# Attention and a quantized feed-forward on one core: what stands between the up and the down product

## The chip, the core and the metric

The kernel runs on one NeuronCore of a Trainium2 chip. Its engines work side by side, each through its own list of instructions: TensorE (PE in the rows; PEld is its weight load), VectorE (DVE), ScalarE (ACT), GpSimd (POOL) and SyncE (SP), which issues all the transfers spoken of here. They wait for each other by semaphores, named `s_...` in the code. The metric is the device time of one execution in microseconds (us), as the median of several. Most executions agree within 0.3%.

## The reference

`x` is 16 x 512 tokens of 512 values. First comes a cross attention to a context of 120 tokens, then this feed-forward on `x`, with 512 values in, 1536 in the middle and 512 out:

```python
x = x + _L0_xattn_ref(_layernorm(x), ctx, ctx, Wq, Wk, Wv, Wo)
x = x + _L0_ffn_ref(_layernorm(x), w_gate, w_up, w_down)

def act_qdq(x):                      # one scale for the whole tensor
    scale = jnp.maximum(jnp.max(jnp.abs(x)) / 32767.0, 1e-12)
    return jnp.clip(jnp.round(x / scale), -32768.0, 32767.0) * scale

def _L0_ffn_ref(x, w_gate, w_up, w_down):
    x = act_qdq(x)
    up = act_qdq(x @ lpbq_dequant(w_up).T)       # weights to 4 bits, by blocks of 32
    gate = act_qdq(x @ lpbq_dequant(w_gate).T)
    sig = fixed_qdq_u16(jax.nn.sigmoid(gate))    # round(65536 sig), at most 65535
    gate = act_qdq(gate * sig)
    o = act_qdq(gate * up)
    return o @ lpbq_dequant(w_down).T
```

Each `act_qdq` needs the largest absolute value of its whole input. So nothing of a stage behind it can be rounded to levels until every token has been through the stage ahead.

## The kernel before

The stages run one after the other: attention, gate, up, down. Levels are whole numbers up to 32767; as a pair of fp16 values (a high part and a low part that holds the rest) they go through TensorE in three matmuls per product.

In gate and in up there are 16 blocks `i` of 512 tokens and 12 groups `ot` of 128 middle values. One product is 12 matmuls into one PSUM bank. ScalarE copies the bank to `OB` (`act_evict`, L1629). Four groups make a chunk `m` (48 in all, 128 x 2048 values); VectorE takes its maximum and SyncE stores it. TensorE may be at most eight products ahead of ScalarE's copies (`pe_product` waits on `s_ev`).

Up interleaves the gate's second half. For chunk `m`, `act_gated` (L1814 to L1820) makes gate levels `GQ` of the stored gate values `GL`, then their sigmoid `SG` and its levels `SQ`. VectorE multiplies to `GS` and takes maxima, GpSimd multiplies by up's copy to `PR`, VectorE takes the maximum of that. SyncE's list (`sp_up`) stores the gate levels `gq_s`, loads the gate values two chunks ahead, stores up's chunk `up_s`, loads token levels `XB` once a block, and at the second group of block 0 turns the down weights by twelve transposing transfers into `WT0` (L1781). On the last chunk of up VectorE works group by group (L1856 to L1863), then reduces, GpSimd takes the maximum over the partitions (L1902), and VectorE makes the scales in `gm`.

Between up and down the largest value of the rounded product `gate * up` has to be found. `amf` holds a maximum of the unrounded product for each of 192 places of 512 columns (by `arf` over all partitions). In `dve_down` (L2176 on) VectorE marks those that may hold the largest, `ux` against a bound, and counts them, with their block and their group in the block (tables `ib` and `ik`, filled by GpSimd in `pool_gate`). The three sums go to `mi`, from which each engine loads them into registers (`count`, `one_sp`). Where just one place is left, `choose` takes the short arm: SyncE loads its two 128 x 512 pieces, ScalarE and VectorE compute their exact product (`look_act`, `look_dve`), `dve_chosen` takes the maximum, TensorE brings it to all partitions (`pe_down`), and VectorE makes the last scales. Else the long arm goes through the candidate chunks by nested branches; its code lies between the short arm and what comes after. This input takes the short arm.

Down multiplies chunk by chunk. For chunk `m`, ScalarE makes the sigmoid `SGd` and its levels `SQd` (`act_sigmoid`), VectorE `GSd` and up's levels `BQ` (`dve_gate_up`), ScalarE `AQ` (`act_levels`), VectorE the product `OQ` (`dve_product`), ScalarE its high part in `OH` (`act_high`), VectorE the low part (L2151). Chunk 0 goes in four quarters (`dve_first_product`, L2157 and L2163), and TensorE's first 48 matmuls follow it (`pe_first_rows`); the other chunks feed `pe_rows` (L2057). `dve_out` adds the residual `XRd` and SyncE stores the result.

The order of the work is the order in which the code is written; there is no planner. The functions that the change touches, with the lines of the profile:

Of the kernel before, what the change touches and what calls it, by code (L numbers as in the profile page):

```python
# [94 lines left out]
def build(nc, x, ctxt, wq, wk, wv, wo, w_gate, w_up, w_down, cosq, sinq, cosk, sink, eye, out, scr):  # L95
    x1_d, g_d, gq_d, up_d, xt_d, wt_d, sr_d = scr
    stack = ExitStack()
    with stack:
# [1393 lines left out]
        ib, ik = sbuf(stack, "ib", [128, 16, 12]), sbuf(stack, "ik", [128, 16, 12])  # L1492
# [239 lines left out]
        def pool_gate(e):  # L1732
            e.wait_ge(s_g, 4)
            for i in range(16):
                e.memset(pw[:, :, i:i + 1], float(2 ** i))
                e.memset(ib[:, i, :], float(i))
            for i in range(12):
                t = e.memset(ik[:, :, i:i + 1], float(i))
            t.then_inc(s_pw, 1)
            for t in range(NJ):  # L1740
                k, m = job(t)
                if k is not None:
                    e.wait_ge(s_wh, k + 1)
# [28 lines left out]
        def sp_up(e):  # L1772
            for i in range(B):
                for ot in range(NO):
                    m = 3 * i + ot // 4
                    if ot == 0 and i + 1 < B:
                        sp_load_levels(e, i + 1)
                    if ot == 1 and i == 0:
                        e.wait_ge(s_mm, 12 * B)
                        for t in range(NO):  # L1780
                            e.dma_start_transpose(WT0[:, t, :, :, :].rearrange("p a k o -> p (a k) o"),  # L1781
                                                  wt_d[2, t].rearrange("o a i -> o (a i)")).then_inc(s_wtd, 16)
                    a = ot // 2 if m == 0 and ot in (0, 2) else m + 1 if m and ot % 4 == 0 and m + 1 < NC else None
# [124 lines left out]
        WD = WT0.rearrange("p (r c) a k o -> p r c a k o", r=4)  # L1908
        AQ, BQ = sbufs(st, "AQ", 2, [128, 2048], I16), sbufs(st, "BQ", 2, [128, 2048], I16)
        SGd, SQd = sbuf(st, "SGd", [128, 2048]), sbuf(st, "SQd", [128, 2048], I32)  # L1910
        GSd = sbuf(st, "GSd", [128, 2048])
        OQ = sbufs(st, "OQ", 2, [128, 2048], I16)
        OH = sbufs(st, "OH", 2, [128, 2, NO, 512], FP16)
        XRd, Y = sbufs(st, "XRd", 2, [128, 4, 512]), sbufs(st, "Y", 2, [128, 4, 512])
        ux = sbuf(st, "ux", [128, 196])
        um = sbuf(st, "um", [128, 3, 192])
# [9 lines left out]

        def tiles(m):

            return m + 4


        def count(e, name):

            e.wait_ge(s_cand, 8)
            regs[name] = [e.alloc_register(f"m{name}{k}") for k in range(3)] + [e.alloc_register(f"b{name}"), e.alloc_register(f"n{name}")]
            e.reg_load(regs[name][4], mi[0:1, 0:1])

        def one_sp(e):
            rb, rk = e.alloc_register("rb"), e.alloc_register("rk")
            e.reg_load(rb, mi[0:1, 1:2])  # L1940
            e.reg_load(rk, mi[0:1, 2:3])
# [55 lines left out]
        def choose(e, name, one, look, sem_, inc_, finish=None):  # L1997
# [4 lines left out]
            with e.Else():  # L2002
                e.wait_ge(s_cand, 13)
# [7 lines left out]
        def dve_chosen(e):  # L2011
# [73 lines left out]
        def act_sigmoid(e, m):  # L2085
            e.wait_ge(s_al[m % 3], 16 * (m // 3 + 1))
            if m >= 1:
                e.wait_ge(s_dsq, 2 * m)
            e.activation(SGd[:], AL[m % 3], ACT.Sigmoid, scale=gm[:, 2:3]).then_inc(s_dsq, 1)
            e.wait_ge(s_dsq, 2 * m + 1)  # L2090
            if m >= 1:
                e.wait_ge(s_dgs, m)
            e.activation(SQd[:], SGd[:], ACT.Copy, scale=65536.0).then_inc(s_dsq, 1)  # L2093
# [19 lines left out]
        def act_down(e):  # L2113
            e.wait_ge(s_g, 15)
            act_sigmoid(e, 0)
# [4 lines left out]
            act_sigmoid(e, 1)  # L2120
            for m in range(1, NC):
                act_levels(e, m)
                if m + 1 < NC:
                    act_sigmoid(e, m + 1)
                act_high(e, m)

        def dve_gate_up(e, m):
# [4 lines left out]
            e.scalar_tensor_tensor(GSd[:], SQd[:], 65535.0, AL[m % 3], ALU.min, ALU.mult).then_inc(s_dgs, 1)  # L2132
# [43 lines left out]
        def dve_down(e):  # L2176
# [121 lines left out]
```

## Time and profile before

| what | us |
|---|---|
| median of 3 runs (lowest, highest) | 2372.98 (2372.72, 2377.24) |
| the profiled execution, as a whole | 2381.01 |
| its span, first to last instruction | 2378.9 |
| TensorE busy in it | 2245.7 (94%) |
| VectorE, ScalarE, GpSimd busy | 1679.1, 1284.7, 703.6 |

Gate's matmuls start at 838.6, up's at 1338.8; up's end at 1841.8 and the last of down at 2373.7. The granted clock of TensorE was 0.981 of full speed over the span. Times in the rows count from the start of the span. A row's bracket says how long its engine had been idle and for whom it waited.

### The profile page before, as it was taken

How to read it: one execution, taken by the hardware profiler on the slowest of the kernel's cores; microseconds unless marked ns; L12 is line 12 of the kernel's file. 1: busy time of each engine (PE TensorE's matmuls, PEld its weight loads, DVE VectorE, ACT ScalarE, POOL GpSimd, SP SyncE). 2: the span in 40 equal slices, each digit the busy share in tenths (PEclk: the TensorE clock that was granted, in tenths of full speed). 3: DMA queues.
4: the chain of work that ended last, by engine and by line, in shares of the span. 5: the costliest groups of instructions: out<-in, count | busy, mean ns of one | idle time of the engine just before them, and what ended most of it. 6: DMA issues, size and time to landing. Idle time of an engine off the chain costs nothing. (4 is left out here: it accounts for less than half of the span.)

```text
span 2378.9 us, 32353 instructions
## 1 busy us (share of the span) xinstructions
PE 2245.7 (94%) x12869; PEld 1013.1 (43%) x12869; DVE 1679.1 (71%) x1702; ACT 1284.7 (54%) x1195; POOL 703.6 (30%) x493
## 2 busy tenths in 40 slices
PE   5898999989998899999999999999999599999999
PEld 3443444434443344444444444444444244444444
DVE  6555888788876657545543489888888777777774
ACT  3345554545443223222322588778876677777772
POOL 3454666656654311000100155444444000000000
PEclk9899999999999999999999999999999799999999
DMA  6333565555667558778875798777777465555552
GB/s 189 91 105 111 170 175 165 163 168 168 183 155 164 136 175 258 256 250 263 264 244 182 217 369 299 286 282 283 283 287 286 160 243 214 211 211 213 215 228 88
DMA packets 286712, 500.20 MB, mean 210 GB/s; under 512 B 187500, under 2 KB 189804, under 8 KB 249692
## 3 DMA queue, kind: packets, MB, share of 16 engines
q1 hardware_dynamic: 286556, 498.09, 64.1%
q8 instruction: 101, 1.65, 0.3%
q14 instruction: 55, 0.45, 0.1%
HBM read 247.75 MB, written 186.58 MB: 183 GB/s over the span
## 5 line engine op out<-in xcount | busy, mean ns | idle before, releaser
L1609 PE MATMUL banks<-XB,WT 128*128 128x512 f16 x2304 | 499.0, 380 | 4.0 <-ACT OB L1629 4.0
L1609 PE MATMUL banks<-XB,W 128*128 128x512 f16 x2304 | 500.4, 381 | 2.3 <-ACT XB L1635 2.3
L2057 PE MATMUL banks<-W,OH 128*128 128x512 f16 x2256 | 489.4, 380 | 7.1 <-DVE OH L2151 7.1
L1629 ACT ACTIVATE OB<-banks,uns 128x512 f32<-128x512 f32 x384 | 255.1, 684 | 394.5 <-PE banks L1609 389.2
L1609 PEld LDWEIGHTS banks<-XB,WT 128*128 128x128 f16 x2304 | 225.7, 98 | 277.2 <-ACT OB L1629 4.4
L1609 PEld LDWEIGHTS banks<-XB,W 128*128 128x128 f16 x2304 | 226.0, 98 | 276.2 <-issue 5.3
L2057 PEld LDWEIGHTS banks<-W,OH 128*128 128x128 f16 x2256 | 221.2, 98 | 275.3 <-DVE OH L2151 7.6
L1891 POOL TENSOR_TENSOR PR<-GS,OB 128x2048 f32<-128x2048 f32 x46 | 221.0, 4805 | 262.6 <-ACT OB L1629 242.2
L1718 DVE TENSOR_REDUCE amx<-OB 128x1 f32<-128x2048 f32 x48 | 109.7, 2285 | 239.2 <-ACT OB L1629 239.2
L922 ACT ACTIVATE P<-banks 120x2048 f32<-120x2048 f32 x60 | 112.3, 1872 | 154.0 <-PE banks L652 153.9
L721 PE MATMUL banks<-XC,AH 128*128 128x512 f16 x768 | 181.5, 388 | 3.9 <-POOL AH L1419 3.9
L1262 DVE TENSOR_REDUCE MX<-banks 128x16 f32<-128x1920 f32 x64 | 137.6, 2150 | 59.3 <-PE banks L688 51.9
L670 PE MATMUL banks<-XD,WQ 128*128 128x512 f16 x768 | 177.0, 380 | 1.9 <-ACT QE L943 0.8
L1855 DVE TENSOR_REDUCE amf<-PR 128x4 f32<-128x2048 f32 x47 | 107.5, 2286 | 49.7 <-POOL PR L1891 49.2
L2111 ACT ACTIVATE OH<-OQ 128x2048 f16<-128x2048 int16 x47 | 89.5, 1904 | 95.9 <-DVE OQ L2146 94.9
L1389 POOL TENSOR_TENSOR QW<-QW,sq 128x512 f32<-128x512 f32 x64 | 86.9, 1358 | 146.4 <-DMA QW<-QE 146.4
L2174 DVE SCALAR_TENSOR_TENSOR Y<-banks,gm,XRd 128x512 f32<-128x512 f32 x64 | 46.3, 745 | 118.8 <-PE banks L2057 118.8
L2132 DVE SCALAR_TENSOR_TENSOR GSd<-SQd,XD 128x2048 f32<-128x2048 int32 x48 | 109.9, 2289 | 18.6 <-ACT SQd L2093 18.6
L1837 DVE SCALAR_TENSOR_TENSOR GS<-SQ,GQ 128x2048 f32<-128x2048 int32 x48 | 109.5, 2282 | 18.1 <-ACT SQ L1820 18.1
L670 PEld LDWEIGHTS banks<-XD,WQ 128*128 128x128 f16 x768 | 70.1, 98 | 113.8 <-issue 34.3
L721 PEld LDWEIGHTS banks<-XC,AH 128*128 128x128 f16 x768 | 72.7, 99 | 92.0 <-issue 13.8
L1839 DVE TENSOR_REDUCE amg<-GS 128x1 f32<-128x2048 f32 x48 | 109.7, 2286 | 1.7
(266 smaller groups left out, 2928.8 us busy)
## 6 DMA issues: line engine op xcount, KB each, us to landing
g_s<-OB SPq DMA_DIRECT2D x48, 1024.0 KB, 5.9
GL<-g_s SPq DMA_DIRECT2D x48, 1024.0 KB, 8.2
up_s<-OB SPq DMA_DIRECT2D x48, 1024.0 KB, 4.9
XA<-up_s SPq DMA_DIRECT2D x32, 1024.0 KB, 9.4
gq_s<-GQ SPq DMA_DIRECT2D x48, 512.0 KB, 5.2
XD<-gq_s SPq DMA_DIRECT2D x48, 512.0 KB, 6.7
XA<-in_x SPq DMA_DIRECT2D x16, 1024.0 KB, 7.7
QW<-QE SPq DMA_DIRECT2D x128, 128.0 KB, 2.9
```

The lines of the kernel that those rows point to most:

```text
L670: t = e.matmul(BQ_.rearrange("p (j t) -> p j t", j=4), WQ[:, a, k, c * 128:(c + 1) * 128], XT[b % 2][:, xa, :, k, :], start=(n == 0 and k ...
L721: t = e.matmul(o_bank(u), AH[b % 2][:, a, k, j * 128:(j + 1) * 128], WO[:, wa, k, :], start=(n == 0), stop=(n == 11))
L922: e.activation(P[0:SK], PB[0:SK, 0:4, :], ACT.Exp, scale=SM_SCALE).then_inc(s_p, 1)
L1262: e.tensor_reduce(MX[:, :, :, mc].rearrange("p j g -> p g j"), PB[:, 0:4, 0:4 * SK].rearrange("p g (j s) -> p g j s", j=4), AX.X, ALU.max) ...
L1609: t = e.matmul(pk[:].rearrange("p (j t) -> p j t", j=4), WT[w][:, ot, wa, kk, :], XB[i % 2][:, xa, :, kk, :], start=(kk == 0 and wa == 0 a ...
L1629: e.activation(OB[n % 3][:, r, :], bank[(k + 4) % 8][:], ACT.Copy, scale=uns[:, 12 * w + ot:12 * w + ot + 1]).then_inc(s_ev, 1)
L1718: e.tensor_reduce(amx[:, m:m + 1], flat(OB[m % 3][:]), AX.X, ALU.max, apply_absolute_value=True).then_inc(s_gr, 1)
L1837: e.scalar_tensor_tensor(GS[m % 2][:], SQ[m % 2][:], 65535.0, GQ[m % 2][:], ALU.min, ALU.mult).then_inc(s_gs, 1)
L1839: e.tensor_reduce(amg[:, m:m + 1], GS[m % 2][:], AX.X, ALU.max, apply_absolute_value=True).then_inc(s_gsm, 1)
L1891: e.tensor_tensor(PR[:], GS[m % 2][:].rearrange("p (a t) -> p a t", a=4), OB[(NC + m) % 3][:], ALU.mult).then_inc(s_pr, 1)
L2057: t = e.matmul(pk[:].rearrange("p (r n) -> p r n", r=4), OH[i % 2][:, a, ot, j * 128:(j + 1) * 128], WD[:, :, c, wa, o4, :], start=(ot == ...
L2132: e.scalar_tensor_tensor(GSd[:], SQd[:], 65535.0, AL[m % 3], ALU.min, ALU.mult).then_inc(s_dgs, 1)
```

## The change

It has five parts.

1. ScalarE makes the sigmoids of down's chunks 0 and 1 and their levels among up's last copies. `act_sigmoid` is cut in two for that; the levels of chunk 1 go to `XRd[0]` instead of `SQd`.
2. The three sums of the search become one word: each place has the weight 1 + 256 block + 4096 group, and one VectorE operation compares, multiplies and adds up. Registers take it apart. GpSimd fills the new table with 192 memsets of one column.
3. VectorE's products of chunks 1 to 5 move from behind the branch into it (into both arms, by `dve_chosen`).
4. The down weights are turned one a chunk, behind the store of up's chunks 0 to 11.
5. Some down buffers change places, and SyncE's load of the first residual waits for chunk 1's `GSd`.

```diff
@@ pool_gate
             for i in range(16):
                 e.memset(pw[:, :, i:i + 1], float(2 ** i))
-                e.memset(ib[:, i, :], float(i))
-            for i in range(12):
-                t = e.memset(ik[:, :, i:i + 1], float(i))
+                for k in range(12):
+                    t = e.memset(ib[:, i, k:k + 1], 1.0 + 256.0 * i + 4096.0 * k)
             t.then_inc(s_pw, 1)
@@ sp_up
-                    if ot == 1 and i == 0:
-                        e.wait_ge(s_mm, 12 * B)
-                        for t in range(NO):
-                            e.dma_start_transpose(WT0[:, t, :, :, :].rearrange("p a k o -> p (a k) o"),
-                                                  wt_d[2, t].rearrange("o a i -> o (a i)")).then_inc(s_wtd, 16)
...
                         e.dma_start(chunk(up_d, m), flat(OB[n % 3][:])).then_inc(s_ob[n % 3], 16)
+                        if m < NO:
+                            e.dma_start_transpose(WT0[:, m, :, :, :].rearrange("p a k o -> p (a k) o"),
+                                                  wt_d[2, m].rearrange("o a i -> o (a i)")).then_inc(s_wtd, 16)
@@ act_up
                     act_evict(e, 1, i, ot)
+                    if i == B - 1 and ot == 7:
+                        act_sigmoid(e, 0)
+                    if i == B - 1 and ot == 8:
+                        act_sigmoid_levels(e, 0)
+                    if i == B - 1 and ot == 9:
+                        act_sigmoid(e, 1)
+            act_sigmoid_levels(e, 1)
@@ count, one_sp
-            e.reg_load(regs[name][4], mi[0:1, 0:1])
+            e.reg_load(r[5], mi[0:1, 0:1])
+            e.reg_alu(r[4], r[5], 255, ALU.bitwise_and)
...
-            e.reg_load(rb, mi[0:1, 1:2])
-            e.reg_load(rk, mi[0:1, 2:3])
+            e.reg_alu(rb, regs["sp"][5], 8, ALU.logical_shift_right)
+            e.reg_alu(rb, rb, 15, ALU.bitwise_and)
+            e.reg_alu(rk, regs["sp"][5], 12, ALU.logical_shift_right)
@@ dve_chosen
             dve_first_product(e)
+            dve_gate_up(e, 1)
+            for m in range(1, 6):
+                dve_product(e, m)
@@ sp_down
                 elif i == 1:
                     e.wait_ge(s_lv, 5 * NC)
+                else:
+                    e.wait_ge(s_dgs, 2)
                 e.dma_start(XRd[i % 2][:], x1_d[i]).then_inc(s_dxr[i % 2], 16)
@@ act_down
             e.wait_ge(s_g, 15)
-            act_sigmoid(e, 0)
             count(e, "act")
             choose(e, "act", one_act, look_act, s_la, 2)
             act_levels(e, 0)
             act_high(e, 0)
-            act_sigmoid(e, 1)
@@ dve_gate_up
-            e.scalar_tensor_tensor(GSd[:], SQd[:], 65535.0, AL[m % 3], ALU.min, ALU.mult).then_inc(s_dgs, 1)
+            e.scalar_tensor_tensor(GSd[:], sqd(m), 65535.0, AL[m % 3], ALU.min, ALU.mult).then_inc(s_dgs, 1)
@@ dve_down
-            e.tensor_scalar(um[:, 0, :], ux[:, 0:192], ux[:, 193:194], None, ALU.is_ge).then_inc(s_cand, 1)
+            e.scalar_tensor_tensor(um[:], ux[:, 0:192], ux[:, 193:194], ib[:].rearrange("p a b -> p (a b)"),
+                                   ALU.is_ge, ALU.mult, accum_out=ms[:, 0:1]).then_inc(s_cand, 1)
             e.wait_ge(s_cand, 4)
-            e.tensor_tensor(um[:, 1, :], um[:, 0, :], ib[:].rearrange("p a b -> p (a b)"), ALU.mult).then_inc(s_cand, 1)
-            e.tensor_tensor(um[:, 2, :], um[:, 0, :], ik[:].rearrange("p a b -> p (a b)"), ALU.mult).then_inc(s_cand, 1)
-            e.wait_ge(s_cand, 6)
-            e.tensor_reduce(ms[:, 0:3], um[:], AX.X, ALU.add).then_inc(s_cand, 1)
-            e.wait_ge(s_cand, 7)
-            e.tensor_copy(mi[:, 0:3], ms[:, 0:3]).then_inc(s_cand, 1)
+            e.tensor_copy(mi[:, 0:1], ms[:, 0:1]).then_inc(s_cand, 1)
...
             choose(e, "dve", one_dve, look_dve, s_lv, 5, dve_chosen)
-            dve_gate_up(e, 1)
-            for m in range(1, 6):
-                dve_product(e, m)
```

SyncE at the start of up, before: `XB` are token levels, `gq_s` the stored gate levels, `GL` the gate values, `W` the down weights, `up_s` up's stored chunks.

```order
L1756 DMA XB<-xt_s 128x4096
L1786 DMA gq_s<-GQ 128x2048
L1762 DMA GL<-g_s 128x2048
L1781 DMA_TRANSPOSE W<-wt_s 128x8x128 x12
L1786 DMA gq_s<-GQ 128x2048
L1762 DMA GL<-g_s 128x2048
L1792 DMA up_s<-OB 128x2048
```

The same place now:

```order
L1755 DMA XB<-xt_s 128x4096
L1780 DMA gq_s<-GQ 128x2048
L1761 DMA GL<-g_s 128x2048
L1780 DMA gq_s<-GQ 128x2048
L1761 DMA GL<-g_s 128x2048
L1786 DMA up_s<-OB 128x2048
L1788 DMA_TRANSPOSE W<-wt_s 128x8x128
L1780 DMA gq_s<-GQ 128x2048
```

The twelve transposes stood ahead of the second gate level store and of the gate load behind it; now one stands behind each of up's first twelve stores.

ScalarE from up's last two chunks to the branch, before: `OB` are up's copies, `SGd` and `SQd` the sigmoid of down's chunk and its levels, `mi` the word of the search.

```order
L1629 ACTIVATE OB<-banks,uns 128x512 x8
L2089 ACTIVATE SGd<-XD,gm 128x2048
L2093 ACTIVATE SQd<-SGd 128x2048
L1936 TENSOR_LOAD mi
L1998 COMPARE_AND_BRANCH
L1964 ACTIVATE XRd<-OH,gm 128x512
```

The same place now:

```order
L1629 ACTIVATE OB<-banks,uns 128x512 x4
L2110 ACTIVATE SGd<-XD,gm 128x2048
L1629 ACTIVATE OB<-banks,uns 128x512
L2120 ACTIVATE SQd<-SGd 128x2048
L1629 ACTIVATE OB<-banks,uns 128x512
L2110 ACTIVATE SGd<-XD,gm 128x2048
L1629 ACTIVATE OB<-banks,uns 128x512 x2
L2120 ACTIVATE XRd<-SGd 128x2048
L1947 TENSOR_LOAD mi
L1948 REGISTER_ALU
L2011 COMPARE_AND_BRANCH
L1977 ACTIVATE XRd<-OH,gm 128x512
```

Two sigmoids and the first levels moved ahead of copies of the last chunk, the second levels behind the last copy.

VectorE at the end of chunk 0 in the short arm, before: `OQ` is the product, `OH` its parts.

```order
L2163 SCALAR_TENSOR_TENSOR OQ<-AQ,gm,BQ 128x512
L2157 TENSOR_TENSOR OH<-OQ,OH 128x512 x2
L1998 UNCONDITIONAL_BRANCH
L2005 TENSOR_LOAD mi x3
L1987 REGISTER_ALU
```

The same place now, with `GSd` the gate's product and `BQ` up's levels of chunks 1 and 2:

```order
L2189 SCALAR_TENSOR_TENSOR OQ<-AQ,gm,BQ 128x512
L2183 TENSOR_TENSOR OH<-OQ,OH 128x512 x2
L2158 SCALAR_TENSOR_TENSOR GSd<-XRd,XD 128x2048
L2162 TENSOR_SCALAR BQ<-XA,gm 128x2048
L2172 SCALAR_TENSOR_TENSOR OQ<-AQ,gm,BQ 128x2048
L2158 SCALAR_TENSOR_TENSOR GSd<-SQd,XD 128x2048
L2162 TENSOR_SCALAR BQ<-XC,gm 128x2048
L2177 TENSOR_TENSOR OH<-OQ,OH 128x2048
```

In before the jump over the long arm came right behind chunk 0; now chunk 1 follows and the jump comes behind chunk 5.

## Rows read from the trace of the kernel before

**Rows 1.** Chain of waits, last part: start us, us, what.

```profile
1884.36 489.37 PE banks L2057 x2256
```

**Rows 2.** Windows: stretch, length, busy us (and count) by engine, PEclk, DMA share, GB/s.

```profile
1380.36:1384.31 3.95, 0.00 (x0) 0.00 (x0) 0.59 (x1) 3.92 (x4) 0.00 (x0) 0.94 1.01 424
1384.31:1387.26 2.95, 2.95 (x8) 1.04 (x9) 2.92 (x2) 2.95 (x4) 1.19 (x1) 0.51 0.99 415
...
1877.22:1884.36 7.14, 0.01 (x1) 0.00 (x1) 5.66 (x5) 6.55 (x5) 0.00 (x0) 0.85 0.50 193
1884.36:1889.01 4.65, 4.65 (x11) 1.64 (x12) 3.34 (x2) 4.62 (x3) 0.00 (x0) 0.50 0.95 372
1889.01:2373.73 484.72, 484.71 (x2246) 219.57 (x2244) 351.52 (x244) 342.28 (x179) 0.00 (x0) 1.00 0.53 204
```

**Rows 3.** Timeline, start of up: start us, us, engine, line, what [idle <- for whom].

```profile
1346.09 21.43 SPq L1781 DMA_TRANSPOSE W<-wt_s  x12
...
1351.51 2.00 ACT L1814 ACTIVATE GQ<-GL,gm 128x2048 int16<-128x2048 f32 x1
...
1368.24 0.38 SPq L1762 DMA_DIRECT2D GL<-g_s  x1
...
1377.71 2.00 ACT L1814 ACTIVATE GQ<-GL,gm 128x2048 int16<-128x2048 f32 x1 [10.88 <-DMA GL<-g_s]
```

**Rows 4.** Timeline, SyncE in the gate stage.

```profile
1051.55 3.40 SPq L1583 DMA_TRANSPOSE WT<-wt_s  x1
```

**Rows 5.** Windows, gate stage with one transpose a chunk, and up without.

```profile
1040.00:1060.00 20.00, 20.00 (x94) 9.11 (x93) 5.89 (x9) 5.50 (x8) 0.00 (x0) 1.00 0.92 281
...
1430.00:1800.00 370.00, 370.00 (x1716) 167.76 (x1715) 323.57 (x146) 297.38 (x250) 165.71 (x36) 1.00 0.80 289
```

**Rows 6.** Timeline, up's last chunk.

```profile
1839.20 0.69 ACT L1629 ACTIVATE OB<-banks,uns 128x512 f32<-128x512 f32 x1 [1.90 <-PE banks L1609]
...
1841.79 0.68 DVE L1858 TENSOR_REDUCE amu<-OB 128x1 f32<-128x512 f32 x1
```

**Rows 7.** Timeline, from the scales to the exact product.

```profile
1848.26 2.00 ACT L2089 ACTIVATE SGd<-XD,gm 128x2048 f32<-128x2048 int16 x1 [5.78 <-DVE gm L1883]
...
1849.25 0.32 DVE L2186 TENSOR_SCALAR um<-ux 128x192 f32<-128x192 f32 x1
1849.60 0.36 DVE L2188 TENSOR_TENSOR um<-um,ib 128x192 f32<-128x192 f32 x1
...
1851.05 0.17 DVE L2193 CAST mi<-ms 128x3 int32<-128x3 f32 x1
...
1852.77 0.36 SPq L1945 DMA_DIRECT2D OH<-gq_s  x1
...
1856.11 0.72 ACT L1964 ACTIVATE XRd<-OH,gm 128x512 f32<-128x512 int16 x1 [3.91 <-SPq L1948]
...
1857.60 0.69 DVE L1972 SCALAR_TENSOR_TENSOR Y<-Y,OH 128x512 f32<-128x512 int32 x1 [1.75 <-ACTq L1952]
...
1860.07 2.00 ACT L2099 ACTIVATE AQ<-GSd,gm 128x2048 int16<-128x2048 f32 x1 [2.58 <-issue]
```

**Rows 8.** Timeline, VectorE between chunk 0 and chunk 1.

```profile
1867.65 0.43 DVE L2157 TENSOR_TENSOR OH<-OQ,OH 128x512 f16<-128x512 int16 x1 [0.36 <-ACT OH L2106]
...
1871.49 2.29 DVE L2132 SCALAR_TENSOR_TENSOR GSd<-SQd,XD 128x2048 f32<-128x2048 int32 x1 [3.41 <-ACT SQd L2093]
```

**Rows 9.** Timeline, VectorE, low part of chunk 6.

```profile
1925.30 1.22 DVE L2151 TENSOR_TENSOR OH<-OQ,OH 128x2048 f16<-128x2048 int16 x1
```

**Rows 10.** Timeline, start of gate: GpSimd and VectorE.

```profile
838.22 0.58 POOL L1738 MEMSET ik<- 128x16 f32 x12
...
863.68 1.16 POOL L1744 TENSOR_TENSOR PR<-SG,PR 128x512 f16<-128x512 f32 x1 [24.88 <-ACT PR L1645]
...
838.44 0.42 DVE L1668 TENSOR_TENSOR XB<-XD,XB 128x512 f16<-128x512 int16 x1
839.45 0.41 DVE L1668 TENSOR_TENSOR XB<-XD,XB 128x512 f16<-128x512 int16 x1
```

More of the change, by code:

```diff
@@ L1491, in build @@
         pw = sbuf(stack, "pw", [128, 3, 16])
-        ib, ik = sbuf(stack, "ib", [128, 16, 12]), sbuf(stack, "ik", [128, 16, 12])
+        ib = sbuf(stack, "ib", [128, 16, 12])
         amf, arf = sbuf(stack, "amf", [128, 194]), sbuf(stack, "arf", [128, 194])
@@ L1909, in build @@
         AQ, BQ = sbufs(st, "AQ", 2, [128, 2048], I16), sbufs(st, "BQ", 2, [128, 2048], I16)
-        SGd, SQd = sbuf(st, "SGd", [128, 2048]), sbuf(st, "SQd", [128, 2048], I32)
+        OQ = sbufs(st, "OQ", 2, [128, 2048], I16)
         GSd = sbuf(st, "GSd", [128, 2048])
-        OQ = sbufs(st, "OQ", 2, [128, 2048], I16)
         OH = sbufs(st, "OH", 2, [128, 2, NO, 512], FP16)
+        SQd, SGd = sbuf(st, "SQd", [128, 2048], I32), sbuf(st, "SGd", [128, 2048])
         XRd, Y = sbufs(st, "XRd", 2, [128, 4, 512]), sbufs(st, "Y", 2, [128, 4, 512])
         ux = sbuf(st, "ux", [128, 196])
-        um = sbuf(st, "um", [128, 3, 192])
+        um = sbuf(st, "um", [128, 192])
         uc = sbuf(st, "uc", [128, 2, 48])
@@ L1925, in build, with sqd @@
         regs = {}
+        def sqd(m):
+            return flat(XRd[0][:]).bitcast(I32) if m == 1 else SQd[:]
         def tiles(m):
@@ L1932, in count @@
         def count(e, name):
-            e.wait_ge(s_cand, 8)
-            regs[name] = [e.alloc_register(f"m{name}{k}") for k in range(3)] + [e.alloc_register(f"b{name}"), e.alloc_register(f"n{name}")]
-            e.reg_load(regs[name][4], mi[0:1, 0:1])
+            e.wait_ge(s_cand, 5)
+            regs[name] = [e.alloc_register(f"m{name}{k}") for k in range(3)] + [e.alloc_register(f"{w}{name}") for w in "bnc"]
+            r = regs[name]
+            e.reg_load(r[5], mi[0:1, 0:1])
+            e.reg_alu(r[4], r[5], 255, ALU.bitwise_and)
         def one_sp(e):
             rb, rk = e.alloc_register("rb"), e.alloc_register("rk")
-            e.reg_load(rb, mi[0:1, 1:2])
-            e.reg_load(rk, mi[0:1, 2:3])
+            e.reg_alu(rb, regs["sp"][5], 8, ALU.logical_shift_right)
+            e.reg_alu(rb, rb, 15, ALU.bitwise_and)
+            e.reg_alu(rk, regs["sp"][5], 12, ALU.logical_shift_right)
             vb = e.snap(rb, min_val=0, max_val=15)
@@ L2002, in choose @@
             with e.Else():
-                e.wait_ge(s_cand, 13)
+                e.wait_ge(s_cand, 10)
                 for k in range(3):
@@ L2088, in act_sigmoid, with act_sigmoid_levels @@
                 e.wait_ge(s_dsq, 2 * m)
+            else:
+                e.wait_ge(s_sq, 2 * NC)
             e.activation(SGd[:], AL[m % 3], ACT.Sigmoid, scale=gm[:, 2:3]).then_inc(s_dsq, 1)
+        def act_sigmoid_levels(e, m):
             e.wait_ge(s_dsq, 2 * m + 1)
-            if m >= 1:
+            if m >= 2:
                 e.wait_ge(s_dgs, m)
-            e.activation(SQd[:], SGd[:], ACT.Copy, scale=65536.0).then_inc(s_dsq, 1)
+            else:
+                e.wait_ge(s_gs, NC)
+                e.wait_ge(s_gqd[0], 16 * (NC // 2))
+                e.wait_ge(s_gqd[1], 16 * (NC // 2))
+            e.activation(sqd(m), SGd[:], ACT.Copy, scale=65536.0).then_inc(s_dsq, 1)
         def act_levels(e, m):
@@ L2124, in act_down @@
                     act_sigmoid(e, m + 1)
+                    act_sigmoid_levels(e, m + 1)
                 act_high(e, m)
@@ L2185, in dve_down @@
             e.wait_ge(s_cand, 3)
-            e.tensor_scalar(um[:, 0, :], ux[:, 0:192], ux[:, 193:194], None, ALU.is_ge).then_inc(s_cand, 1)
+            e.scalar_tensor_tensor(um[:], ux[:, 0:192], ux[:, 193:194], ib[:].rearrange("p a b -> p (a b)"),
+                                   ALU.is_ge, ALU.mult, accum_out=ms[:, 0:1]).then_inc(s_cand, 1)
             e.wait_ge(s_cand, 4)
-            e.tensor_tensor(um[:, 1, :], um[:, 0, :], ib[:].rearrange("p a b -> p (a b)"), ALU.mult).then_inc(s_cand, 1)
-            e.tensor_tensor(um[:, 2, :], um[:, 0, :], ik[:].rearrange("p a b -> p (a b)"), ALU.mult).then_inc(s_cand, 1)
-            e.wait_ge(s_cand, 6)
-            e.tensor_reduce(ms[:, 0:3], um[:], AX.X, ALU.add).then_inc(s_cand, 1)
-            e.wait_ge(s_cand, 7)
-            e.tensor_copy(mi[:, 0:3], ms[:, 0:3]).then_inc(s_cand, 1)
+            e.tensor_copy(mi[:, 0:1], ms[:, 0:1]).then_inc(s_cand, 1)
             e.memset(amx[:], 0.0).then_inc(s_cand, 1)
             e.tensor_reduce(uc[:, 0, :], ux[:, 0:192].rearrange("p (c r) -> p c r", r=4), AX.X, ALU.max).then_inc(s_cand, 1)
-            e.wait_ge(s_cand, 10)
+            e.wait_ge(s_cand, 7)
             e.scalar_tensor_tensor(uc[:, 1, :], uc[:, 0, :], ux[:, 193:194], pw[:].rearrange("p a b -> p (a b)"),
                                    ALU.is_ge, ALU.mult).then_inc(s_cand, 1)
-            e.wait_ge(s_cand, 11)
+            e.wait_ge(s_cand, 8)
             e.tensor_reduce(ms[:, 3:6], uc[:, 1, :].rearrange("p (a b) -> p a b", a=3), AX.X, ALU.add).then_inc(s_cand, 1)
-            e.wait_ge(s_cand, 12)
+            e.wait_ge(s_cand, 9)
             e.tensor_copy(mi[:, 3:6], ms[:, 3:6]).then_inc(s_cand, 1)
```

## The prediction, made before the changed kernel was run

> **What bounds the kernel.** I read the chain of waits first. It ends in one unbroken piece of 489.37 us of down matmuls, L2057, from 1884.36 [rows 1]: from there on TensorE alone sets the end. So I asked the windows where TensorE stands still or runs slow before that. The first place is early in up: no matmul for 3.95 us, then 8 in 2.95 us at a granted clock of 0.51, the 1.2 GHz level [rows 2]. The second is between up and down: after the first 48 down matmuls it is idle for 7.14 us, and then 11 matmuls take 4.65 us at clock 0.50 [rows 2]. At the full clock a matmul costs 484.72 / 2246 = 0.2158 us [rows 2]. The kernel gets shorter only if one of these stretches does. All terms are differences against the profiled execution: span 2378.9, 2381.01 us as a whole, 8.03 above the median 2372.98 of the runs shown. I carry the difference over to the median unchanged.
>
> **Transposes one a chunk.** In before, the twelve transposes of the down weights hold SyncE's queue for 21.43 us from 1346.09. The load of chunk 3's gate values stands behind them and is issued at 1368.24. ScalarE idles 10.88 us for it until 1377.71, and TensorE its 3.95 us for ScalarE's copies [rows 2, 3]. The slow 2.95 us follow: from the first to the eighth start seven intervals, which take 7 x 0.2158 = 1.51 us at full clock, so the fall costs 1.44. In after only chunk 1's store of gate levels stands ahead of that load; ScalarE has these levels at 1353.51 (1351.51 + 2.00) [rows 3], so the load goes out at about 1354. Even with the 9.5 us that it took in before (1368.24 to 1377.71) it lands at 1363.5, ahead of 1366.83 (1377.71 less 10.88), where ScalarE wants it. What ends last there is then TensorE itself. Gain 3.95 + 1.44 = 5.39 us.
>
> Each transpose now stands behind the store of up's chunk and ahead of the next chunk's level store and gate load. One costs 21.43 / 12 = 1.79 us of queue in a row of twelve; in the gate stage, where the other weights are already turned one a chunk, one held the queue 3.40 us [rows 4]. A gate load has two chunks (20.7 us) less ScalarE's first pass (2.0 us) from issue to use; with 9.5 to land and 3.4 of delay about 6 us are left. On the transfer engines a chunk without a transpose keeps a share of 0.80 of 10.36 us busy, 8.3 us; with 1.79 it is 10.1, just under the chunk. The nearest row with both loads, the gate stage, shows a share of 0.92 with TensorE busy 20.00 of 20.00 us at clock 1.00 [rows 5]. I take 0 for the cost; without that cover it is up to one stall of 5.39, the whole gain.
>
> **Sigmoid among up's copies.** Ahead of the last chunk's first three copies ScalarE gets a sigmoid, a level pass and another sigmoid, 2.00 us each by the sigmoid's row [rows 7]. The gap between copies is 1.90 us [rows 6], so the copies slip by 0.1, 0.2 and 0.3 us; the fourth has nothing new ahead of it. VectorE takes them late: the third, done at 1839.89 (1839.20 + 0.69), it begins to read at 1841.79 [rows 6], 1.9 us later. Cost 0. Without the cover it would be 0.3. In before ScalarE ran the first sigmoid at 1848.26 beside VectorE's search [rows 7]; taking it away from there gains nothing by itself, since the search was later.
>
> **Search in one word.** From 1849.25 VectorE does a compare (0.32), two products (0.36 each), a reduction and a conversion that ends at 1851.22 (1851.05 + 0.17): 1.97 us [rows 7]. In after one operation on 192 elements with its sum, then the conversion. The sum in the same operation does not occur in this trace: from below it costs as the product, 0.36, from above as product and compare together, 0.68. I take 0.42, nearer the product since it reads the same two tensors; with 0.04 and the conversion's 0.17 it ends at 1849.88, 1.34 us earlier (bounds 1.1 and 1.4).
>
> SyncE then needs 1.55 us from the conversion's end to the first issue at 1852.77 [rows 7]. Two of its three register loads become three register operations. Neither is shown alone. The 1.55 hold three loads, a branch and the address work; in five equal parts two loads are 0.62. The operation between the two issues took some 0.15, so three cost 0.45. I take a gain of 0.2, with bounds from a loss of 0.4 to a gain of 0.9. [...]
>
> So the candidate's two pieces, ScalarE's 1856.11 and VectorE's 1857.60 [rows 7] come 1.55 us earlier. VectorE must be there too: its preparation of chunk 0 starts where its search ends, 1.34 earlier, and of the 1.75 us that it waited for ScalarE [rows 7] only 0.2 must go. ScalarE's levels of chunk 0 follow its leaving the branch, 2.58 us behind its last pass, at 1860.07 [rows 7]; they move with it. The reduction, the two tiny matmuls and the first rows move as a block: 1.55 us.
>
> **Five chunks inside VectorE's branch.** In before VectorE ended the last low part of chunk 0 at 1868.08 (1867.65 + 0.43) and began chunk 1 at 1871.49, released by ScalarE's level pass [rows 8]. That pass stood behind chunk 0's high parts. In after it was done at the end of up, and no jump lies between. Chunk 1 starts at once: 1871.49 - 1868.08 - 0.03 = 3.38 us. All behind it, the levels, the product and the low part of chunk 1, up to the matmuls at 1884.36 [rows 1], keeps its order and moves by 1.55 + 3.38 = 4.93. The first rows end 1.55 earlier, so TensorE's gap shrinks from 7.14 to 3.76 us. Of the slow matmuls I expect as many as behind the 3.95 us of up [rows 2]: loss 1.44 instead of 4.65 - 11 x 0.2158 = 2.28, a gain of 0.84 (bounds 0 and 2.28).
>
> The jump over the untaken arm now comes after chunk 5. ScalarE's own cost 2.58 us [rows 7]. The cover: chunk 6's low part began at 1925.30 [rows 9], while TensorE came to chunk 6 at about 1884.36 + 2.28 + 5 x 10.36 = 1938.4; 12 us of stock, of which the jump takes 2.6. The trade rests on the page's rule too: the Trainium skill (Runtime: NRT & Kernel Launch, Instruction fetch mechanics) says that instructions are fetched ahead in straight line only and that a taken jump to a far target stalls. The 2.58 us agree with it, and by it the stall isn't gone, only moved under cover.
>
> **Small edits.** GpSimd gets 192 small memsets in place of 28: at 0.58 / 12 = 0.05 us each some 8 us more, from 838.8 (838.22 + 0.58) to 847; its next work is at 863.68 after 24.88 us idle [rows 10]. Cost 0. VectorE's first low parts run beside them now: the one that overlapped the memsets in before took 0.42 us, as those later did (0.41) [rows 10]. If they doubled, three of them would put at most 1.3 us on the first gate matmuls. The Trainium skill (GPSIMD Engine Reference, Key points) says that GpSimd shares its SBUF interfaces with VectorE and contends with VectorE's instructions of two SBUF inputs, as these are; the row shows no contention, so I stay at 0. SyncE's new wait ahead of the first residual load has nothing urgent behind it: loads of later pairs already waited for more.
>
> **Sum.** 5.39 + 1.55 + 3.38 + 0.84 = 11.16. Profiled: 2381.01 - 11.16 = 2369.9. Median: 2361.8 us.
>
> **Rivals.**
> 1. The stall in up stays: transfers are so full (10.1 of 10.36 us) that a gate load is late once all the same. For it: the share of 0.97. Against: 6 us of slack and the gate stage. Only 5.77 is gained: 2367.2.
> 2. The moved jump or fetch isn't covered, or VectorE stalls as long inside the longer arm, by the page's rule above: 2.6 less, 2364.4. For it: ScalarE's 2.58; against: straight code, 12 us of stock.
> 3. The early sigmoid doesn't help, because something else holds chunk 1 (its loads, ScalarE's exit): 3.38 + 0.84 stay away, 2366.0. Against: the order of the code puts the loads of its pairs in up.
> 4. Slower: the transposes make the gate loads late again and again in the first twelve chunks. Each time TensorE stops, the clock falls, and 5.39 us go, as before [rows 2]. From three stalls on (one in place of the old, two new) it loses: -5.77 + 10.78 = +5.0, 2378.0. It decides where a load takes over about 15 us to land.
>
> **Chances.** Forecast 0.63 (its own range 2359.5 to 2364), rival 1 0.11, rival 2 0.10, rival 3 0.06, rival 4 0.05, mixtures near no change 0.05. Within 0.2% (4.7 us, what a measurement here can tell from nothing) lie the mixtures alone: 0.05. Faster 0.63 + 0.11 + 0.10 + 0.06 = 0.90, slower 0.05. The range takes in rivals 1 to 3 and the bounds of search and clock: 2359 to 2367.5.
>
> **What would show it.** Right: no idle time of TensorE in up after its first matmul, SyncE's transposes alone in twelve places, ScalarE's sigmoids between the last copies, VectorE's chunk 1 directly behind chunk 0's last low part, and some 4 us idle before L2057's successor. Wrong: a wait of ScalarE for gate loads in up, an idle VectorE behind chunk 0, or any gap in the down matmuls.

## The result and the profile after

The changed kernel takes 2363.56 us (median of 5 runs, 2362.97 to 2365.88); the kernel before took 2377.24 beside it (5 runs, 2372.72 to 2379.45). The ratio is 0.9953, 95% interval 0.9941 to 0.9964: 11.2 us less, between 8.6 and 14.0. The forecast was 11.16 less, 2361.8; the measured time lies in its range.

The two profiled executions differ by more, 2381.01 and 2363.16. 4.30 us of that lie ahead of up: VectorE's last reduction of the gate stage starts at 1342.01 before and at 1337.71 after, and 3.8 of them are there before the gate stage begins, in code that the change leaves alone. In the traces of the eleven runs below the same reduction starts anywhere from 1334.94 to 1346.40. So I compare the traces from that reduction on, by differences between marks (us):

| stretch | before | after | change | forecast |
|---|---|---|---|---|
| that reduction to the maximum over partitions (L1902, now L1907) | 504.05 | 498.48 | -5.57 | -5.39 |
| from there to the search's converted word | 5.16 | 3.80 | -1.36 | -1.34 |
| word to the issue of the candidate's first piece | 1.55 | 1.25 | -0.30 | -0.20 |
| issue to VectorE's first pass over the pieces | 4.83 | 4.63 | -0.20 | 0 |
| that pass to the end of chunk 0's last low part | 10.48 | 10.48 | 0 | 0 |
| from there to the start of chunk 1 | 3.41 | -0.08 | -3.49 | -3.38 |
| start of chunk 1 to the other down matmuls | 12.87 | 12.86 | 0 | 0 |
| these matmuls | 489.37 | 487.11 | -2.26 | -0.84 |
| all, with the last output pass | 1032.50 | 1019.31 | -13.19 | -11.16 |

The end of the chain of waits after the change (start us, us, what; it answers to [rows 1]):

```profile
1869.13 487.11 PE banks L2075 x2256
```

Windows after (columns as in [rows 2]): the first twelve chunks of up and the rest of it, the first rows, the gap, and the start of the other matmuls.

```profile
1335.75:1460.00 124.25, 124.25 (x577) 56.37 (x576) 109.00 (x53) 106.53 (x89) 61.96 (x13) 1.00 0.92 324
...
1460.00:1800.00 340.00, 340.00 (x1577) 154.10 (x1575) 293.96 (x132) 274.00 (x230) 149.80 (x33) 1.00 0.79 290
...
1853.26:1865.55 12.29, 12.28 (x48) 5.00 (x48) 9.57 (x10) 8.71 (x7) 0.00 (x0) 0.85 0.37 130
1865.55:1869.13 3.58, 0.00 (x0) 0.00 (x0) 3.58 (x4) 3.02 (x3) 0.00 (x0) 1.00 0.01 2
1869.13:1873.78 4.65, 4.64 (x22) 2.15 (x23) 3.34 (x2) 4.62 (x3) 0.00 (x0) 1.00 0.94 344
```

TensorE is busy through the whole start of up, with the transfer engines at 0.92 instead of the rest's 0.79. The gap is 3.58 us. Behind it 22 matmuls start in the 4.65 us in which 11 did before [rows 2]: the clock did not fall.

The timeline at the start of up (it answers to [rows 3]):

```profile
1349.67 0.38 SPq L1761 DMA_DIRECT2D GL<-g_s  x1
...
1354.74 2.05 SPq L1788 DMA_TRANSPOSE W<-wt_s  x1
...
1357.52 0.44 SPq L1761 DMA_DIRECT2D GL<-g_s  x1
...
1362.39 2.02 ACT L1811 ACTIVATE GQ<-GL,gm 128x2048 int16<-128x2048 f32 x1
```

The load of chunk 3 goes out at 1349.67, and the pass over it at 1362.39 shows no wait, where it waited 10.88 us. A transpose holds the queue 2.0 us in the median (1.7 to 3.2, twelve of them).

The timeline of up's last chunk (it answers to [rows 6]):

```profile
1822.16 1.99 ACT L2110 ACTIVATE SGd<-XD,gm 128x2048 f32<-128x2048 int16 x1
...
1825.65 1.91 ACT L2120 ACTIVATE SQd<-SGd 128x2048 int32<-128x2048 f32 x1 [0.80 <-DMA gq_s<-GQ]
...
1829.93 0.68 ACT L1629 ACTIVATE OB<-banks,uns 128x512 f32<-128x512 f32 x1
...
1831.92 0.67 DVE L1863 TENSOR_REDUCE amu<-OB 128x1 f32<-128x512 f32 x1
```

The level pass waited 0.80 us for the store of the gate levels whose place it takes, a wait that the forecast did not price; still the third copy ends at 1830.61, 1.3 us before VectorE reads it.

The timeline from the search to the exact product (it answers to [rows 7]):

```profile
1839.38 0.42 DVE L2212 SCALAR_TENSOR_TENSOR um<-ux,ib 128x192 f32<-128x192 f32 x1
1839.72 0.08 DVE L2212 DVE_READ_ACCUMULATOR um<-ux,ib 128x1 f32 x1
1839.84 0.15 DVE L2215 CAST mi<-ms 128x1 int32<-128x1 f32 x1
...
1841.24 0.37 SPq L1958 DMA_DIRECT2D OH<-gq_s  x1
...
1845.87 0.69 DVE L1985 SCALAR_TENSOR_TENSOR Y<-Y,OH 128x512 f32<-128x512 int32 x1 [1.34 <-ACTq L1965]
...
1848.63 2.00 ACT L2126 ACTIVATE AQ<-GSd,gm 128x2048 int16<-128x2048 f32 x1 [2.87 <-issue]
```

The sum within the operation shows as an instruction of its own, 0.08 us, behind 0.42.

VectorE between chunk 0 and chunk 1 (it answers to [rows 8]):

```profile
1855.92 0.43 DVE L2183 TENSOR_TENSOR OH<-OQ,OH 128x512 f16<-128x512 int16 x1 [0.36 <-ACT OH L2133]
1856.27 2.28 DVE L2158 SCALAR_TENSOR_TENSOR GSd<-XRd,XD 128x2048 f32<-128x2048 int32 x1
```

Chunk 1 follows with no wait at all.

### The profile page after: what moved, and what is told of

Same layout as the page of the kernel before. It is cut to its first block and busy times, and to the rows that moved or that the text cites. A ratio compares the mean times of both kernels' runs of the same rounds, so it can differ in the third digit from the quotient of the medians.

```text
span 2361.4 us, 32522 instructions
## 1 busy us (share of the span) xinstructions
PE 2244.5 (95%) x12869; PEld 1011.8 (43%) x12869; DVE 1674.1 (71%) x1700; ACT 1284.8 (54%) x1195; POOL 708.7 (30%) x657
```

## The experiments

All were profiled; the runs with intervals were timed beside the kernel before, the first four on one chip (before: 2373.06 us) and the next four on another occasion (2377.99). The last three are one execution each. The table has, by the same marks, up, the time from chunk 0's last low part to chunk 1, TensorE's gap ahead of the other down matmuls, these matmuls, and the whole from up's start. It is blank where chunk 1's gate product, the mark, stands elsewhere.

| kernel | up | to chunk 1 | gap | matmuls | whole |
|---|---|---|---|---|---|
| before | 504.05 | 3.41 | 7.1 | 489.37 | 1032.50 |
| changed | 498.48 | -0.08 | 3.6 | 487.11 | 1019.31 |
| only the transposes spread | 498.48 | 3.41 | 6.3 | 488.56 | 1026.09 |
| transposes in a row again | 502.55 | -0.08 | 4.1 | 488.79 | 1025.31 |
| products behind the branch | 498.49 | 2.49 | 6.3 | 489.79 | 1024.65 |
| chunk 1's sigmoid late | 498.48 | 3.42 | 6.1 | 488.75 | 1024.72 |
| changed, again | 498.52 | -0.07 | 3.4 | 487.11 | 1019.39 |
| low part first | 498.51 | -0.09 | 2.3 | 487.11 | 1018.35 |
| early gate product | 498.49 | | none | 486.93 | 1017.76 |
| the same with idle matmuls | 498.52 | | none | 486.93 | 1016.63 |
| memset of 512 | 498.48 | -0.09 | 4.2 | 488.79 | 1021.76 |
| memset of 1280 | 498.50 | -0.09 | 5.0 | 488.75 | 1022.38 |
| four transposes a chunk | 499.51 | -0.09 | 2.4 | 488.79 | 1022.12 |

**Only the transposes spread.** To the kernel before:

```diff
-                    if ot == 1 and i == 0:
-                        e.wait_ge(s_mm, 12 * B)
-                        for t in range(NO):
...
+                        if m < NO:
+                            e.dma_start_transpose(WT0[:, m, :, :, :].rearrange("p a k o -> p (a k) o"),
+                                                  wt_d[2, m].rearrange("o a i -> o (a i)")).then_inc(s_wtd, 16)
```

> The kernel before with one part of the change alone: the down weights turned one a chunk. Theory (the queue was blocked once): TensorE's stall of 4.0 us at the start of up and the slow matmuls behind it go, the time from the start of up's first chunk to the last maximum over partitions shrinks by 5.4 to 5.6 us, nothing else moves; about -5.5 us (ratio 0.9977). Rival (transfers are too full, the transposes cost about as much spread): up's length changes by less than 2 us or ScalarE waits for gate loads in several chunks.

Measured: 2369.62 us, ratio 0.9984 (0.9972 to 0.9996). Up is 5.57 us shorter, ScalarE waits for no gate load, and the search and chunk 1 stand where they stood. The theory holds for up. By the marks the whole is 6.41 us less: the other down matmuls took 0.81 less as well, by a shorter fall of the clock, which the theory did not expect.

**Transposes in a row again.** The same lines moved back in the changed kernel.

> The changed kernel with the twelve transposes in one row again. Theory: up is 5.4 to 5.6 us longer than in the changed kernel, with TensorE's stall back; the stretch between up and down keeps all of its gain (7 to 8 us with the clock), so about -7.7 us against the kernel before (ratio 0.9968). Rival (the two parts overlap, since a busier queue also delays what is loaded for down): less than 6 us of the gain is left.

Measured: 2366.41 us, ratio 0.9966 (0.9954 to 0.9979). The stall is back, but smaller: up is 4.07 us longer, not 5.4 to 5.6. The timeline of this kernel:

```profile
1348.48 20.50 SPq L1780 DMA_TRANSPOSE W<-wt_s  x12
...
1369.70 0.38 SPq L1761 DMA_DIRECT2D GL<-g_s  x1
...
1378.33 2.00 ACT L1813 ACTIVATE GQ<-GL,gm 128x2048 int16<-128x2048 f32 x1 [9.12 <-DMA GL<-g_s]
```

and its windows at the stall and behind it:

```profile
1382.74:1384.94 2.20, 0.00 (x1) 0.01 (x1) 0.60 (x1) 2.20 (x3) 0.00 (x0) 1.00 1.00 419
1384.94:1388.50 3.56, 3.56 (x10) 1.32 (x11) 3.53 (x2) 3.56 (x4) 1.80 (x1) 0.59 1.03 431
```

The row of twelve held the queue 0.93 us less than in before, and the gate load behind it took 0.84 less from its issue to ScalarE's pass (8.63 for 9.47) [rows 3]. So ScalarE waited 9.12 us for it instead of 10.88, 1.76 less, and TensorE stood still 2.20 us instead of 3.95 [rows 2], 1.75 less. The clock fell all the same, to 0.59 in the window; the other 1.9 us of the 4.07 go with that. So the stall is no constant: the theory had its place right and its size wrong. The search and chunk 1 stand as in the changed kernel, which speaks against the rival; the stretch behind up kept its gain but for the clock behind the gap, 1.68 us.

**Products behind the branch.** In the changed kernel:

```diff
             dve_first_product(e)
-            dve_gate_up(e, 1)
-            for m in range(1, 6):
-                dve_product(e, m)
...
             choose(e, "dve", one_dve, look_dve, s_lv, 5, dve_chosen)
+            dve_gate_up(e, 1)
+            for m in range(1, 6):
+                dve_product(e, m)
```

> The changed kernel with VectorE's products of chunks 1 to 5 behind the branch again, the sigmoids still early. Theory A (VectorE's jump over the long arm costs what ScalarE's does, 2.6 to 2.9 us): chunk 1 starts 2.6 to 2.9 us behind chunk 0's last low part instead of at once, TensorE's gap ahead of the other down matmuls is 6.2 to 6.5 us, and the clock falls behind it for some 2.3 us of loss: 5 us longer than the changed kernel. Theory B (the early sigmoid alone freed chunk 1, the jump costs under 0.5 us): same as the changed kernel within 0.5 us.

Measured: 2367.89 us, ratio 0.9977 (0.9967 to 0.9988), and 5.3 us longer than the changed kernel by the marks. VectorE of this kernel:

```profile
1854.11 0.42 DVE L2180 TENSOR_TENSOR OH<-OQ,OH 128x512 f16<-128x512 int16 x1 [0.36 <-ACT OH L2130]
1857.02 2.29 DVE L2155 SCALAR_TENSOR_TENSOR GSd<-XRd,XD 128x2048 f32<-128x2048 int32 x1 [2.48 <-issue]
```

The row names no engine that VectorE waited for. What stands there in its list is the jump over the long arm, and 2.48 us is a little under theory A's 2.6 to 2.9. The fall of the clock behind the gap cost 2.68, where 2.3 was expected. Theory B is out.

**Chunk 1's sigmoid late.** In the changed kernel:

```diff
-                    if i == B - 1 and ot == 9:
-                        act_sigmoid(e, 1)
-            act_sigmoid_levels(e, 1)
...
             act_high(e, 0)
+            act_sigmoid(e, 1)
+            act_sigmoid_levels(e, 1)
```

> The changed kernel with chunk 1's sigmoid and levels behind chunk 0's high parts again, the products still inside the branch. Theory: ScalarE's 3.9 us of sigmoid and levels stand between chunk 0's last high part and chunk 1, so chunk 1 starts 3.4 us later, TensorE's gap is 7.0 us, the clock falls, and the kernel is 5.7 us longer than the changed one (3.4 and 2.3 of clock). Rival (the jump was what held chunk 1 before): less than 1 us longer. Together with the run behind the branch this tells whether either half of the move alone is worth anything.

Measured: 2368.63 us, ratio 0.9976 (0.9967 to 0.9985), 5.4 us longer by the marks. VectorE of this kernel:

```profile
1858.51 2.29 DVE L2157 SCALAR_TENSOR_TENSOR GSd<-XRd,XD 128x2048 f32<-128x2048 int32 x1 [3.41 <-ACT XRd L2117]
```

The clock took 1.64 us of the 5.4, not 2.3. So in before two things lay side by side between chunk 0 and chunk 1: a jump of 2.5 us and ScalarE's 3.4. The products in the branch alone leave the 3.42 and gain nothing there. The early sigmoids alone leave the 2.49 and gain 0.92. Only both together give 3.49.

**Changed, again.**

> The changed kernel once more, unchanged, beside the next three on one chip. Theory (whether the clock falls behind TensorE's 3.6 to 4.1 us gap varies from execution to execution): every VectorE, ScalarE and SyncE step from the scales to chunk 1's low part repeats within 0.2 us; the granted clock behind the gap is either 1.00, and the down matmuls take 487.1 us, or about 0.5 for 3 to 4 us, and they take 488.5 to 488.8. Rival (the gap of this kernel is short enough every time): 487.1 again. The time as a whole: ratio 0.995 to the kernel before.

Measured: 2367.93 us, ratio 0.9955 (0.9939 to 0.9972). The marks repeat within 0.1 us, the gap is 3.4, and the matmuls take 487.11 again. The rival holds for this pair, but the next runs don't let it stand as a rule.

**Low part first.** VectorE's low part of chunk 1 ahead of `BQ` of chunk 2:

```diff
             if m + 1 < NC:
-                dve_gate_up(e, m + 1)
+                dve_gate_up(e, m + 1, up=m != 1)
...
             e.tensor_tensor(v(1), OQ[m % 2][:], v(0), ALU.subtract).then_inc(s_dol, 1)
+            if m == 1:
+                dve_gate_up(e, 2, gate=False)
```

> The changed kernel with chunk 1's low part ahead of chunk 2's rounding of up's values on VectorE. Theory (VectorE's order sets the restart): the other down matmuls start 1.2 us earlier behind the first rows, the gap is 2.4 to 2.9 us instead of 3.6 to 4.1, the later chunks stay hidden; 1.2 us shorter than the changed kernel, and 1.4 to 1.7 more in executions in which the clock no longer falls. Rival (ScalarE's high part ends last): unchanged.

Measured: 2365.14 us, ratio 0.9944 (0.9927 to 0.9962). The restart of TensorE is 1.18 us nearer to chunk 1's start (11.68 for 12.86), so VectorE's order sets it. By the marks the whole is 1.04 less than in the changed kernel timed beside it; the intervals of the two ratios overlap.

**Early gate product.** The run before, and:

```diff
+            e.wait_ge(s_dsq, 2)
+            e.scalar_tensor_tensor(GSd[:, 0:1024], SQd[:, 0:1024], 65535.0, AL[0][:, 0:1024], ALU.min, ALU.mult)
             e.wait_ge(s_ga, 2)
...
+            e.scalar_tensor_tensor(SQd[:].bitcast(FP32), sqd(1), 65535.0, AL[1], ALU.min, ALU.mult).then_inc(s_dgs, 1)
             e.tensor_scalar(gm[:, 12:13], gm[:, 6:7], gm[:, 4:5], 1.0 / 65536.0, ALU.mult, ALU.mult).then_inc(s_g, 1)
...
             act_levels(e, 0)
+            act_levels(e, 1)
             act_high(e, 0)
```

> The run before, and chunk 1's gate product on VectorE ahead of the branch, half of chunk 0's gate product in VectorE's wait for the maximum over partitions, and chunk 1's gate levels on ScalarE ahead of chunk 0's high parts. Theory: chunk 1 is ready before the first rows end, so TensorE's gap is gone and the clock stays full behind it; VectorE's two idle stretches (1.1 and 1.3 us) cover the moved work, and the first exact product comes no more than 0.3 us later. 3.3 to 3.6 us shorter than the changed kernel without its fall of the clock, up to 5.2 with it. Rival (the moved work delays the search's answer as much as it saves): the first product 1.5 us or more later, total gain under 2 us.

Measured: 2362.73 us, ratio 0.9932 (0.9915 to 0.9949); by the marks 1.6 us less than the changed kernel timed beside it, while the intervals of the two ratios overlap. The gap is gone, but the first product of chunk 0 comes 1.2 us later than in the changed kernel, where 0.3 was allowed. GpSimd and VectorE of this kernel:

```profile
1838.92 1.79 POOL L1909 PARTITION_ALL_REDUCE arf<-amf  x1 [10.33 <-DVE amf L1873]
...
1838.70 1.22 DVE L1875 SCALAR_TENSOR_TENSOR GSd<-SQd,XD 128x1024 f32<-128x1024 int32 x1
```

and GpSimd of the changed one:

```profile
1836.19 0.93 POOL L1907 PARTITION_ALL_REDUCE arf<-amf  x1 [10.33 <-DVE amf L1873]
```

VectorE's free 1.1 us were no cover: beside its operation GpSimd's maximum took 1.79 instead of 0.93, and the scales wait for that. This is 0.86 of the 1.2 us; the other 0.37 lie between the loads' issue and the first pass (5.00 for 4.63), a stretch that varies from run to run. The expectation failed in this step: the delay lies between the theory's 0.3 and the rival's 1.5, and the gain is under 2 us, as the rival had it.

**The same with idle matmuls.** `warm` does 128 x 512 matmuls into a bank that nobody reads.

```diff
+            warm(e, 72)
             e.wait_ge(s_g, 17)
...
+            warm(e, 9)
             pe_first_rows(e)
```

> The run before, with 72 matmuls of no use to the result on TensorE between up's end and the search's answer and 9 more ahead of the first rows. Theory (the fall of the clock in the first rows costs what rows show): the first 48 rows take 10.4 instead of 12.3 us, and with no gap behind them the end comes 1.9 us earlier than in the run before. Rival (they delay the small matmuls of the search's answer, or chunk 1 is late and a gap opens): the first product up to 2 us later, or a gap of 1 to 2 us; no gain.

Measured: 2365.53 us, ratio 0.9933 (0.9914 to 0.9953); by the marks 1.1 us less than the run before, not 1.9. Windows of this kernel, the 72, the 9 and the first rows:

```profile
1840.43:1855.20 14.77, 14.77 (x70) 6.72 (x69) 13.36 (x31) 3.44 (x4) 1.78 (x1) 1.00 0.27 99
1860.41:1864.23 3.82, 3.82 (x11) 1.34 (x11) 3.54 (x10) 3.30 (x5) 0.00 (x0) 0.50 0.49 204
1864.23:1868.00 3.77, 3.77 (x16) 1.62 (x15) 3.31 (x6) 3.37 (x4) 0.00 (x0) 0.85 0.01 2
```

The 72 ran at full clock, but TensorE then idled 3.03 us, and the 9 ran at 0.50 and took 4.0 us. The 48 first rows took 11.1 us instead of the 13.3 of the run before, but they began 3.75 us behind the small matmuls instead of 2.60, since the 9 still ran. Neither the theory nor the rival holds: part of the slow stretch moved from the first rows to matmuls of no use. In time this and the run before can't be told apart.

**Memsets ahead of chunk 1's low part.** In the changed kernel, with 1280 for 512 in the second:

```diff
+            if m == 1:
+                e.memset(flat(Y[1][:])[:, 0:512], 0.0)
             e.wait_ge(s_doh, tiles(m))
```

> The changed kernel with one memset of 512 columns, some 0.6 us of no use, ahead of chunk 1's low part on VectorE. Theory (the gap's length decides whether the clock falls behind it, the limit lying between the 3.59 us without and the 4.09 with a fall): the gap is 4.0 to 4.2 us, the down matmuls behind it take 488.5 to 488.8 us instead of 487.1, and 0.6 us of VectorE cost 2.0 to 2.3. Rival (it falls or not by something else than the gap): 487.1 and a cost of 0.6.

> The same with a memset of 1280 columns, some 1.4 us. Theory: the gap is 4.8 to 5.0 us and the down matmuls take 488.5 to 489.8 us; the cost is 2.8 to 4.1 us. Rival: 487.1 and a cost of 1.4.

Measured, one execution each (2365.57 and 2363.46 us, which alone rank nothing): gaps of 4.22 and 4.95 us, the matmuls 488.79 and 488.75, as the theory had it. So the half microsecond on VectorE (0.50 by the marks) cost 2.2 with the clock's 1.68, and 1.30 cost 2.9. The window of the 512 kernel right behind its gap:

```profile
1868.28:1870.78 2.50, 2.50 (x8) 1.01 (x9) 2.20 (x1) 2.47 (x2) 0.00 (x0) 0.62 0.94 360
```

**Four transposes a chunk.**

```diff
-                        if m < NO:
+                        for t in range(4 * m, min(4 * m + 4, NO)):
```

> The changed kernel with the down weights turned four a chunk, behind the first three stores of up, where the changed kernel turns one behind each of twelve. Theory (there are some 6 us of slack a chunk for SyncE's queue): four transposes hold the queue 7 to 8 us ahead of the next gate load; the load is late by 0 to 2 us, ScalarE waits a little, and TensorE, which may run eight products ahead, still does not stall: up takes 498.5 us as in the changed kernel. Rival (the slack is smaller than worked out): a stall of TensorE of 1 us or more and up longer than 500 us.

Measured, one execution (2369.36 us): up 499.51, 1.0 longer than in the changed kernel. SyncE and ScalarE of this kernel:

```profile
1365.93 12.30 SPq L1788 DMA_TRANSPOSE W<-wt_s  x4
...
1386.34 2.00 ACT L1811 ACTIVATE GQ<-GL,gm 128x2048 int16<-128x2048 f32 x1 [5.26 <-DMA GL<-g_s]
```

The four behind the first store held the queue 6.95 us, those behind the second 12.30 and those behind the third 11.20, where 7 to 8 was expected; why it was longer no run shows. ScalarE waited for gate loads in two places, 5.26 and 8.91 us, and TensorE 0.85 for token levels; behind that its clock stayed at 1.00. This lies between the theory (loads 0 to 2 us late, no stall) and the rival (1 us of stall or more). The theory's slack holds for one a chunk and not for four. This run also has a surprise behind the branch: a gap of only 2.40 us, and windows at clock 0.57 and 0.74 behind it. Its first rows, and the start of the other matmuls:

```profile
1856.59 13.47 PE L2087 MATMUL banks<-W,OH 128*128 128x512 f16 x48 [2.60 <-ACT OH L2133]
...
1872.47:1874.97 2.50, 2.50 (x7) 0.94 (x8) 2.20 (x1) 2.47 (x2) 0.00 (x0) 0.57 0.87 292
```

The gap was shorter because the first rows ran longer, 13.47 us for 12.29 in the changed kernel; rows and gap together make 15.87 in both, since VectorE sets the gap's end. And the length of the gap alone does not decide on the clock: 2.40 us with a fall here, 2.20 in up with the transposes in a row, and 2.27, 3.38 and 3.58 without. Of the gaps in up and behind the first rows all from 3.95 us on had one. What else decides stays open.

## Why the prediction was right, and where it was off

- Transposes: right in place and size in the profiled pair (5.57 for 5.39). The run with them in a row again shows that the stall varies with the queue, 4.1 there. The cost of spreading was 0, with the transfer share of 0.92 that the gate stage had shown [rows 5]; the forecast's own sum, 10.1 of 10.36 us, was too high, as it added time of SyncE's queue to busy time of the transfer engines.
- Early sigmoids: cost 0 as forecast, through VectorE's lateness. Up is 498.48 us both with the transposes spread alone and with all of the change. The margin of the third copy shrank from 1.9 to 1.3 us, where the forecast's own delays leave 1.6; it had missed the wait of the first level pass for a store.
- Search: the conversion ends 1.36 earlier, forecast 1.34. SyncE gained 0.30 in place of 0.20, within the bounds; how that divides between loads and operations no run shows. Another 0.20 from issue to first pass was not forecast and is chance: this stretch varies from 4.63 to 5.00 in the runs above.
- Five chunks in the branch: right, 3.49 for 3.38, and both halves are needed, as the two runs that undo one each show. The jump behind chunk 5 was covered more fully than argued: VectorE shows 0.28 us of idle time there, and 0.06 to 0.12 in the nine other runs with the jump in this place, where it was 2.48 right behind chunk 0. In this place VectorE had worked 4.6 us without a wait, behind chunk 0 only the 0.42 us of one operation; whether that is the reason no run tells. The row of the changed kernel, the first output passes behind chunk 5:

```profile
1902.14 2.73 DVE L2200 SCALAR_TENSOR_TENSOR Y<-banks,gm,XRd 128x512 f32<-128x512 f32 x4 [0.28 <-issue]
```

- The clock behind the gap: the term that was mis-sized. The forecast had the clock fall behind a gap of 3.76 us as it did behind the stall in up, a loss of 1.44, so a gain of 0.84. In both profiles of the changed kernel, with gaps of 3.58 and 3.38, the clock did not fall; the loss was 0 and the gain 2.26, the upper bound. With a fall the loss is 1.64 to 1.68 behind the gaps of 2.4 to 5.0 us and of 6.1 in five of the runs above (1.45 and 2.7 behind two of 6.3). So the size taken for a fall is at the low end of those measured, but the step that missed is that a fall would come at all; no run shows what would have told it beforehand.
- The four rivals did not come true. The nearest to life was the first: with four transposes a chunk, another kernel, the gate loads are late.

That the forecast difference met the measured ratio better (11.16 for 11.2) than the marks (13.19) is no merit: the ratio's interval of 5.4 us holds both. The median forecast, 1.8 low, owes its nearness partly to luck: the kernel before took 2377.24 in more runs, 4.26 above the 2372.98 that the forecast started from, and the two medians then differ by 13.68, 2.5 more than forecast. These misses point opposite ways.

## What to carry to other kernels

When a wait is removed, look for what stood beside it: moving the products past the jump gained nothing alone and the early sigmoids 0.9 us, both together 3.49, and the profile named just the longer wait. A long row of transfers in one engine's list is worth spreading over steps that leave it slack; here the stalls of 2.20 and 3.95 us were paid twice, once as idle time and once at the lower clock. An engine's free microsecond beside another engine's work is not free until it has been tried.

## What was not expected of the hardware

- GpSimd's maximum over partitions took 1.79 and 1.78 us with a VectorE operation of two SBUF inputs beside it, and 0.93 without. The Trainium skill (GPSIMD Engine Reference, Key points) says that the two contend in this case; by that rule, the traces agree here. In the gate stage GpSimd's memsets left VectorE's low parts, which have two SBUF inputs too, at 0.42 to 0.43 us, and only a conversion beside them took 0.82 in place of 0.69. So not every pair of such operations slowed here.
- TensorE's clock fell behind a gap of 2.20 us and behind one of 2.40, and stayed at 1.00 behind one of 3.58.
- The same jump showed 2.48 us of idle time behind chunk 0, and behind chunk 5 0.28 in one execution and 0.06 to 0.12 in nine. Without a jump in that place, in two kernels, there was none.
